# Gathers that read the index table in place, nine whole pieces a neighbour panel, and another order at the first convolution's border

## The diff under test

The gathers take their indices straight from `near_i`, in which each row's four neighbours lie side by side; the copy of one neighbour's column into `ids` and the wait for it go, and the loop over the panels on POOL is written out. Panels 1 to 3 of the neighbour stage multiply nine pieces whole (0 to 8) and split seven, where they multiplied twelve whole and split four. At the border to the first convolution DVE does sums 0 to 2 at piece 0 and sum 3 at piece 5 (all four were at piece 7), PE adds at piece 6 and multiplies by the weights at piece 7 (7 and 8 before), and ACT reads the panel at piece 7 (8 before).

```diff
-WHOLE = {KNN: tuple(range(PIECES - PER_X)), GCN1: (), GCN2: (4, 5, 8, 11), HYPER: (4, 5, 8, 11), NORMED: (6, 7, 8)}
+WHOLE = {KNN: tuple(range(9)), GCN1: (), GCN2: (4, 5, 8, 11), HYPER: (4, 5, 8, 11), NORMED: (6, 7, 8)}
...
 BORDER = {
-    KNN: {"pe": {7: (4,), 8: (6,)}, "act": {0: (0,), 8: (5, 9, 10)}, "dve": {7: (0, 1, 2, 3), 8: (8, 9, 10)}},
+    KNN: {"pe": {6: (4,), 7: (6,)}, "act": {0: (0,), 7: (5,), 8: (9, 10)}, "dve": {0: (0, 1, 2), 5: (3,), 8: (8, 9, 10)}},
...
-        ids, _ = place("ids", [TOP, KT], U32)
...
-            with pool.Fori(0, PANELS) as p:
+            for p in range(PANELS):
                 for n in range(TOP):
 
                     pool.wait_ge(g_used, TOP * p + n + 1)
-                    pool.tensor_copy(ids[:, n, :], tiles(near_i, place(KNN, p))[:, :, n]).then_inc(flag("ids_up"), 1)
-                    wait_apart(pool, flag("ids_up"), TOP * p + n + 1)
                     for k in range(KT):
                         pool.indirect_dma_start(
                             out=gathered[:, k, n, :], out_offset=None, in_=scaled_rows[:, :],
-                            in_offset=bass.IndirectOffsetOnAxis(ap=ids[:, n, k:k + 1], axis=0),
+                            in_offset=bass.IndirectOffsetOnAxis(ap=near_i[:, place(KNN, p) * KT + k, n:n + 1], axis=0),
                         ).then_inc(gathers[n], 16)
```

## The program it belongs to

```python
def _lap_mul(A, x):
    d = 1.0 / jnp.sqrt(jnp.sum(A, axis=-1))
    return d[:, None] * (A @ (d[:, None] * x))
z = jax.nn.leaky_relu(_lap_mul(A, x) @ W1 + b1, negative_slope=0.1)
d2 = jnp.maximum(sq[:, None] + sq[None, :] - 2.0 * (z @ z.T), 0.0)   # sq: row sums of z * z
S = jnp.exp(-jnp.sqrt(d2 + 1e-10) / (2.0 * sigma))
S = jnp.where(ranks < 4, S, 0.0)              # the four nearest of each row
out = _lap_mul(S + A, x) @ W2 + b2
...
x = _layernorm(x + _L0_gnn_ref(x, adj, ...))  # the neighbour layer
x = _layernorm(x + _L1_gnn_ref(x, adj, ...))  # two convolutions, relu(A @ (x @ W) + b)
x = _layernorm(x + _L2_gnn_ref(x, adj, L2_gnn_W))
x = _layernorm(x + _L3_gnn_ref(x, adj, L3_gnn_weight))
```

## Baseline

| | us |
|---|---|
| median of 3 runs | 1742.0 (1740.79 to 1742.63) |
| the profiled execution | 1742.02 |
| its span | 1739.8 |
| PE busy | 1546.0 (89%) |
| DVE busy | 1269.9 (73%) |
| ACT busy | 718.0 (41%) |
| POOL busy | 196.7 (11%) |

### Profiler output for the unedited kernel

The page is one execution under the profiler, slowest core; times in us unless marked ns, Lnnn a source line. Parts: engine busy times, 40 slices in busy tenths (PEclk is TensorE's granted clock), DMA queues, the critical chain, the costliest instruction groups (busy, mean ns, idle before and its releaser), DMA issues.

```text
span 1739.8 us, 17830 instructions
## 1 busy us (share of the span) xinstructions
PE 1546.0 (89%) x5956; PEld 1089.0 (63%) x5956; DVE 1269.9 (73%) x1310; ACT 718.0 (41%) x555; POOL 196.7 (11%) x221
## 2 busy tenths in 40 slices
PE   0478989979797976899998999999999999999997
PEld 0244446757675764645556688887777776667785
DVE  6777626839999999715546777678776788876776
ACT  0000016534434443501112676576664766554453
POOL 0000000000000000777772000000000000000000
PEclk9888989989899999899999999999999999999999
DMA  9967867710000101889977899799988899689992
GB/s 384 410 233 323 302 220 288 290 72 1 12 24 12 36 24 60 301 338 378 358 280 299 323 367 373 279 374 352 367 317 320 350 358 366 260 335 353 371 380 92
DMA packets 76125, 460.41 MB, mean 265 GB/s; under 512 B 10032, under 2 KB 15152, under 8 KB 25392
## 3 DMA queue, kind: packets, MB, share of 16 engines
q1 hardware_dynamic: 57024, 415.26, 61.9%
q10 hardware_dynamic: 14960, 36.18, 5.5%
q0 software_dynamic: 4096, 8.40, 1.4%
HBM read 436.73 MB, written 10.49 MB: 257 GB/s over the span
## 4 chain that ended last, share of the span: by engine, by line
PE 59%; DVE 20%; issue 8%; ACT 3%; POOL 3%; DMA 1%; DVEq 0%; ACTq 0%; POOLq 0%
PE ps L1101 21%; PE ps L1092 12%; PE ps L1107 11%; DVE top_v L1011 8%; PE ps L1126 7%; DVE top_i L1013 4%; POOL gathered L392 2%; PE ps L1054 2%; DVE low L696 2%; PE ps L1135 1%; PE ps L1073 1%; ACT high L423 1%; PE ps L1066 1%; PE ps L1048 1%; DVE low L691 1%
## 5 line engine op out<-in xcount | busy, mean ns | idle before, releaser
L696 DVE TENSOR_TENSOR low<-raw,high 128x2048 fp32r<-128x2048 f32 x218 | 493.4, 2301 | 126.7 <-ACT high L423 124.4
L423 ACT ACTIVATE high<-raw 128x2048 fp32r<-128x2048 f32 x218 | 410.0, 1910 | 153.8 <-PE ps L1107 67.6
L1101 PE MATMUL ps<-high,xh 128*128 128x512 f32 x936 | 302.9, 405 | 22.0 <-ACT high L423 17.6
L1092 PE MATMUL ps<-raw,xh 128*128 128x512 f32 x688 | 303.9, 596 | 4.0 <-ACT scores L632 4.0
L1101 PE MATMUL ps<-high,xl 128*128 128x512 f32 x936 | 290.0, 391 | 0.0
L1107 PE MATMUL ps<-low,xh 128*128 128x512 f32 x936 | 252.2, 391 | 0.6 <-DVE low L696 0.6
L1092 PEld LDWEIGHTS ps<-raw,xh 128*128 128x128 f32 x688 | 130.3, 191 | 153.6 <-issue 147.3
L1101 PEld LDWEIGHTS ps<-high,xh 128*128 128x128 f32 x936 | 174.8, 189 | 72.6 <-ACT high L423 20.9
L1107 PEld LDWEIGHTS ps<-low,xh 128*128 128x128 f32 x936 | 176.6, 189 | 38.9 <-DVE low L696 1.9
L1101 PEld LDWEIGHTS ps<-high,xl 128*128 128x128 f32 x936 | 176.5, 189 | 37.5
L632 ACT ACTIVATE scores<-ps 128x1024 f32<-128x1024 f32 x128 | 122.3, 1028 | 143.1 <-DVE top_i L1013 102.3
(11 more groups left out here) (169 smaller groups left out, 1145.1 us busy)
## 6 DMA issues: line engine op xcount, KB each, us to landing
raw<-at SPq DMA_DIRECT2D x396, 1024.0 KB, 5.8
xh<-t ACTq DMA_DIRECT2D x24, 512.0 KB, 4.1
xr<-x_in ACTq DMA_DIRECT2D x12, 512.0 KB, 4.5
x_after<-t ACTq DMA_DIRECT2D x12, 512.0 KB, 5.4
xr<-x_after ACTq DMA_DIRECT2D x12, 512.0 KB, 6.8
scaled_rows<-t ACTq DMA_DIRECT2D x4, 512.0 KB, 3.3
gathered<-scaled_rows,ids POOLq DMA_INDIRECT x128, 5.7
out<-t ACTq DMA_DIRECT2D x4, 512.0 KB, 6.1
```

Of the source, the lines that this page charges most:

```text
L423: act.activation(high[:, q % HI], raw[:, slot_of(s, q)], ACT.Copy).then_inc(hi_ready, 1)
L696: TT(low[:, slot], raw[:, slot], high[:, q % HI].bitcast(F32), ALU.subtract).then_inc(lo_ready, 1)
L1092: last = mm(acc(p, i * BANK, BANK), xf[b][:, at_tile + j, :], chunk(raw[:, slot, j], i), start=(q, j) == (0, 0), stop=False)
L1101: mm(acc(p, i * BANK, BANK), x_part[:, at_tile + j, :], chunk(high[:, q % HI, j], i), start=(q, j) == (0, 0) and x_part is xh[b], stop=False)
```

## Measured

Faster: a run takes 1.1% less time than it did.

The changed kernel takes 1723.38 us (median of 4 runs, 1721.9 to 1726.31) where the kernel before takes 1742.32 us beside it: a ratio of 0.9892, 95% interval 0.9875 to 0.9909, or 18.9 us less. The profiled execution took 1726.31 us with a span of 1724.5 us; it is the slowest of its four.

The account below looks back on a forecast made before the run. TensorE was taken to set the pace where the change acts. Savings of 4 us (splits), 4.5 us (first later panel) and 10.5 us (border) sum to 19 us, giving 1723 us, range 1716 to 1732.

Parts of the forecast that it names:

- the splits: Three later neighbour panels: nine whole pieces become split, 0.71 us less each, 6.4 us, of which 4 us were estimated to remain.
- the first later panel: Panel 1 of the neighbour stage: without index copies the gathers' wait before TensorE's turned products should go, about 4.5 us.
- the border to the first convolution: Border of neighbour stage and first convolution: reordered sums and work one piece earlier save 11.8 us, of which 10.5 taken.
- TensorE's wait of 7.22 us: At the border, TensorE idles for the last gathered rows, their sums behind four lows on DVE; should vanish, 7.2 us.
- this 1.9 us: At the border, the products after TensorE's first wait run 1.9 us longer; this was counted as saved.
- the second wait: Later at the border, TensorE idles 3.92 us behind the normalisation; 2.7 us of it should go.
- The way to the other side: Gathers: index read in place costs each 0.3 us more, 38 us for 128; time about 1755 us; slower given 0.04.

## Review

### Why the prediction was right

It forecast 1723 us, and 1723.4 was measured. Its three terms were not as exact as their sum. It expected 4 us from the splits (three more pieces of each later panel multiplied as high and low parts), 4.5 us in the first later panel and 10.5 us at the border to the first convolution, 19 in all. In the traces they are 0, 4.9 and 14.8 us, 19.6 in all. That the sum came out so closely is luck: the 4 us too many for the splits and the 4.3 us too few at the border cancel.

**The main cause.** The weighed sums of the last neighbour panel now reach TensorE in time at the border to the first convolution: of the 19.6 us, 14.8 lie there. From the start of the neighbour stage to the first convolution's second panel the profiled execution took 287.1 us before and 267.5 us after. The order of the sums on DVE is the one half of it. Before, the sums stood behind the lows, DVE's subtractions that make the low part of a split piece; DVE's timeline of before:

```profile
924.90 7.26 DVE L696 TENSOR_TENSOR low<-raw,high 128x2048 fp32r<-128x2048 f32 x2 [0.43 <-ACT high L423]
932.08 1.65 DVE L823 TENSOR_SCALAR t<-gathered,near_s 128x128 f32<-128x128 f32 x8
```

After, three sums are done ahead of the border's lows, and the fourth and last starts without a wait for rows (no bracket), at a time at which the first had not begun before:

```profile
925.59 2.19 DVE L822 SCALAR_TENSOR_TENSOR t<-gathered,near_s,t 128x128 f32<-128x128 f32 x8
```

With only the border's old order put back the kernel took 1737.2 us (1743.6 for the kernel before on the same chip), and the stretches took 280.9 us. The rows gathered earlier are the other half: with only the index copies put back the kernel took 1739.0 us, and the stretches 282.8 us. Either half without the other thus gained 6.1 or 4.3 us of 19.6, and at the border alone 1.3 or 3.4 of 14.8. Both runs had nine whole pieces a panel. Whether the new order would need the earlier rows with twelve was not run. By an estimate it would nearly do without them at the border: with copies and twelve whole pieces the last gather started 222 us after the stage's start, with copies and nine 229 us, and there TensorE's wait was 8.2 us.

**The border, predicted at 10.5 us, was 14.8 us.** The account was right in kind and too small. TensorE's wait of 7.22 us before the 16 turned products (those that add the sums through the identity) went, as forecast; so did the slow products behind it. The granted clock shows them, in three stretches of before and one of after (columns: stretch, its length; busy time of PE, PEld, DVE, ACT, POOL; granted clock; DMA share and GB/s):

```profile
925.00:933.60 8.60, 8.60 (x39) 6.90 (x37) 8.60 (x10) 1.92 (x1) 2.69 (x2) 1.00 1.02 415
933.73:940.95 7.22, 0.00 (x0) 0.00 (x1) 6.56 (x24) 0.00 (x0) 0.00 (x0) 0.77 0.85 352
940.95:944.66 3.71, 3.71 (x17) 3.71 (x18) 0.00 (x0) 0.00 (x0) 0.00 (x0) 0.53 0.02 4
```

```profile
930.08:931.86 1.78, 1.78 (x18) 1.78 (x17) 1.78 (x2) 0.00 (x0) 0.00 (x0) 1.00 1.01 414
```

Before, TensorE was idle for 7.22 us, and the 16 turned products behind it ran at 0.53 of the clock, close to the lower level of 1.2 GHz, in 3.71 us; after, without the wait, at the full 2.4 GHz in 1.78 us. The prediction had this 1.9 us. What it sized too low was the second wait, 3.92 us before piece 12 of the first convolution's first panel. It reckoned with 2.7 us, the time of one more piece to hide the work in, and left out the slow products behind that wait (granted clock 0.68 in the 4.2 us after it). The wait went whole, and 1.9 us with it: in the chains of waits, from piece 12 to the second panel's products by the weights, it was 20.9 us before (966.85 to 987.78) and 19.05 after (953.01 to 972.06). The wait itself was for a DMA, the normalised panel on its way to the tile of the next stage, which took 9.2 us to land before and 6.0 us after. TensorE had work for 5.3 us after its sending before and for 8.0 us after, so the earlier order gave the 2.7 us of the forecast; with a landing of 9.2 us again 1.2 us of the wait would have been left, by these numbers. In three other executions of nearly the same border it took 5.6, 8.7 and 8.8 us, and TensorE waited 0.8 us for each of the last two. So about 1 us of this gain hangs on one landing, and why landings differ stays open.

**The first later panel, predicted at 4.5 us, was 4.9 us.** The step was that without the index copies the gathers of panel 0 end earlier, and TensorE no longer waits for their rows in panel 1. From the start of the stage they ended after 61.9 us before (762.48 - 700.57) and after 58.0 us with the index in place (762.43 - 704.40). The wait of 3.06 us vanished, and with the copies put back it returned as 2.80 us.

**The splits, predicted at 4 us, were worth nothing.** This step failed in its size. A split piece does cost TensorE 2.72 us and a whole one 3.43, but panel 2 took 55.66 us before and 55.74 after, and with twelve whole pieces again 55.67. The prediction saw that the lows would stand closer behind the layer norm on DVE and took off 2.4 us of 6.4; in the runs nothing of the 6.4 was left. DVE's timeline of a later panel in the changed kernel:

```profile
886.98 6.70 DVE L693 TENSOR_TENSOR low<-raw,high 128x2048 fp32r<-128x2048 f32 x3 [13.38 <-ACT high L420]
893.59 1.22 DVE L834 TENSOR_TENSOR t<-ps,d_col 128x1024 f32<-128x1024 f32 x1
...
903.33 2.29 DVE L693 TENSOR_TENSOR low<-raw,high 128x2048 fp32r<-128x2048 f32 x1
...
906.26 1.22 DVE L700 TENSOR_TENSOR xl<-t,x_cut 128x1024 f32 x1
907.61 4.49 DVE L693 TENSOR_TENSOR low<-raw,high 128x2048 fp32r<-128x2048 f32 x2
```

The three new lows run just ahead of the layer norm, and not earlier, since ACT makes their high parts only after it has read the finished panel. The norm starts late, and the lows of pieces 13 and 14, which stand between its steps, come 0.4 and 1.3 us after TensorE asks for them. Each time the first low products then take 1.20 us instead of 0.91. That is 0.36 + 1.26 + 2 x 0.29 = 2.2 us a panel, as much as three splits save (3 x 0.71 = 2.1). When ACT read the panel later, so that the lows lay ahead of the norm, the panels fell to 54.97 us, with the same bytes for the DMA queues; so they were held by DVE and not by the queues, though those were 96% busy in panel 2.

The gathers were the next limit. In that run DVE waited 5.47 us for the last rows at the border, and the time stayed where it was. The nine extra lows slow the gathers: with twelve whole pieces again the last gather started 203 us after the stage's start instead of 213, where before the change, with the copies, it started at 222.

**The way to the other side did not come.** It was that an index read in place might cost each gather 0.3 us more. The shortest and the median gather were 0.940 and 0.946 us from the copy and 0.940 and 0.947 us in place, each 0.30 us behind the one ahead.

**What stays open.** The profiled executions with the index in place enter the neighbour stage at 703 to 705 us, those with copies at 700.5 to 701.7. With the room of the copies kept, so that all behind it has the addresses of before, the changed kernel still entered at 704.6 us (ratio to the kernel before 0.9887), and the written-out loop by itself on the kernel before did not change the time (ratio 1.0002). Whether it belongs to the change at all is not shown.

### What to carry to other kernels

Where a late transfer and a crowded queue both lie ahead of the same product, mending one shows little: here, with nine whole pieces a panel, either half alone gained 1.3 or 3.4 us of the 14.8 at the border. Before work is moved from the engine that sets the pace to a helper, look at what stands in the helper's queue at that place, since a cheaper piece on TensorE paid nothing while its low part waited behind a layer norm on DVE. After a wait on TensorE is gone, add to its length what the slower clock behind it cost, here 1.9 us for waits of 4 and of 7 us.

### What the hardware showed unexpectedly

The issue of a gather on POOL stretches while DVE subtracts two tiles of SBUF from each other. POOL's timeline of the changed kernel, beside the norm and the lows of panel 1 (DVE's low of piece 12 runs from 787.30 to 789.59 us, its low of piece 13 from 791.84 to 794.13):

```profile
787.06 0.94 POOL L389 DMA_INDIRECT gathered<-scaled_rows,near_i  x1 [0.30 <-issue]
788.30 2.11 POOL L389 DMA_INDIRECT gathered<-scaled_rows,near_i  x1 [0.30 <-issue]
790.71 0.96 POOL L389 DMA_INDIRECT gathered<-scaled_rows,near_i  x1 [0.30 <-issue]
791.97 2.98 POOL L389 DMA_INDIRECT gathered<-scaled_rows,near_i  x1 [0.30 <-issue]
```

Each of the two gathers that start within a low ends 0.82 us after that low does (790.41 against 789.59, 794.95 against 794.13); the one at 790.71 falls into the norm's scaling, which reads one tile, and takes its usual time.

It goes the other way too. A sum on DVE that usually takes 2.19 us took 4.81 when POOL's addition to `xr` fell into it; first POOL's line, then DVE's two sums:

```profile
866.33 2.35 POOL L395 TENSOR_TENSOR xr<-xr,b_bc 128x1024 f32<-128x1024 f32 x1
```

```profile
861.90 2.19 DVE L822 SCALAR_TENSOR_TENSOR t<-gathered,near_s,t 128x128 f32<-128x128 f32 x8 [0.26 <-DVE t L820]
864.36 4.81 DVE L822 SCALAR_TENSOR_TENSOR t<-gathered,near_s,t 128x128 f32<-128x128 f32 x8 [0.27 <-DVE t L822]
```

The difference, 2.6 us, is about the length of POOL's instruction. The kernel before paid this at the border too: its two lows from 924.90 us took 7.26 us, where two take 4.49, and POOL's addition ran there from 925.39 to 927.79 us. The Trainium skill, "SBUF — State Buffer", section "Who interferes with whom", says that a DVE instruction with two SBUF inputs contends with a GpSimd instruction that reads SBUF, and calls the pair of ports that the two engines share an exclusive lock; the trace agrees, with 4.81 against 2.19 us on DVE and 2.98 against 0.94 us on POOL.
